# One scan instruction in place of a copy and seven additions in the routing table of two expert layers

**Trace summary.** How to read it: one execution, slowest core, us unless ns; L and a number is a source line. 1 busy time by engine, 2 the same in 40 slices (tenths; PEclk the granted TensorE clock), 3 DMA queues, 4 the chain that set the end, 5 groups by cost and what they waited for, 6 DMA issues and landing times. The chain is left out here.

```text
span 1441.8 us, 25141 instructions
## 1 busy us (share of the span) xinstructions
PE 1115.3 (77%) x8340; PEld 716.9 (50%) x8349; DVE 888.5 (62%) x2941; ACT 695.1 (48%) x1263; POOL 560.6 (39%) x716
## 2 busy tenths in 40 slices
PE   8886777778198362499827999859964999879998
PEld 3322222236188352499815777624322677644545
DVE  3599889986456555355478888544664778750100
ACT  2785456644044211122246888627644888632221
POOL 6288879863634316333443222020016655100000
PEclk9899999999589765699959999969985999989999
DMA  2996000001422206111120000020000000020000
GB/s 59 181 214 109 0 0 1 0 1 41 154 62 57 88 1 214 47 46 47 31 71 2 3 2 2 2 46 0 1 10 0 2 3 3 3 83 1 15 0 15
DMA packets 80455, 58.31 MB, mean 40 GB/s; under 512 B 14043, under 2 KB 69221, under 8 KB 80326
## 3 DMA queue, kind: packets, MB, share of 16 engines
q1 hardware_dynamic: 74630, 45.20, 13.9%
q0 software_dynamic: 4544, 9.38, 1.9%
q10 hardware_dynamic: 1152, 2.10, 0.4%
HBM read 28.13 MB, written 28.52 MB: 39 GB/s over the span
## 5 line engine op out<-in xcount | busy, mean ns | idle before, releaser
L654 PE MATMUL bank<-hC,ident 128*128 128x512 f32 x256 | 135.4, 654 | 48.8 <-POOL hC L939 46.8
L939 POOL TENSOR_TENSOR hC<-h,Cs 128x1024 f32<-128x1024 f32 x64 | 150.6, 2353 | 50.1 <-DVE h L838 49.9
L838 DVE TENSOR_TENSOR_SCAN h<-bank,state,dBx 128x512 f32<-128x512 f32 x128 | 157.3, 1270 | 3.5 <-POOL dBx L932 1.5
L1314 POOL DMA_INDIRECT moe_answers<-moe_yw,moe_xg x78 | 83.1, 1066 | 139.9 <-DVE moe_yw L1491 82.1
L2339 DVE CUSTOM_DVE_ANT_0 decay_below<-bank,decay_q_mask 128x256 bf16<-128x256 f32 x256 | 97.5, 419 | 19.9 <-PE bank L2152 19.2
L2339 DVE CUSTOM_DVE_ANT_0 window_below<-bank,window_q_mask 128x192 bf16<-128x192 f32 x256 | 80.5, 353 | 40.3 <-PE bank L2152 38.5
L654 PEld LDWEIGHTS bank<-hC,ident 128*128 128x128 f32 x256 | 47.3, 202 | 112.3 <-POOL hC L939 71.4
L751 ACT ACTIVATE bank<-dt,A 128x512 f32<-128x512 f32 x128 | 83.2, 683 | 28.4 <-DVE h L838 27.2
L2279 ACT ACTIVATE decay_pb<-bank 128x512 f32<-128x512 f32 x128 | 76.2, 598 | 34.0 <-PE bank L2167 33.4
L1385 PE MATMUL bank<-moe_xgT,moe_wac 128*128 128x128 f32 x624 | 87.1, 285 | 6.5 <-issue 4.1
L1400 PE MATMUL bank<-moe_wd,moe_hT 128*128 x624 | 83.1, 278 | 5.5 <-DVE moe_hT L1478 2.6
(11 more groups left out here) (465 smaller groups left out, 2845.9 us busy)
## 6 DMA issues: line engine op xcount, KB each, us to landing
moe_slots<-blank SPq DMA_DIRECT2D x16, 1040.0 KB, 15.9
moe_xg<-moe_slots SPq DMA_DIRECT2D x78, 65.0 KB, 1.8
moe_wa<-in_moe_w SPq DMA_DIRECT2D x2, 2048.0 KB
moe_back<-moe_answers SPq DMA_DIRECT2D x8, 256.0 KB, 5.4
moe_back<-moe_answers ACTq DMA_DIRECT2D x8, 256.0 KB, 6.0
moe_wu<-in_moe_wu SPq DMA_DIRECT2D x1, 2048.0 KB
deep_w<-in_deep_w SPq DMA_DIRECT2D x3, 512.0 KB, 5.1
moe_answers<-moe_yw,moe_xg POOLq DMA_INDIRECT x78
```

The lines of the kernel that those rows point to most:

```text
L654: last = nc.tensor.matmul(sum_bank(hh)[:], k.ident[:], hC[:, u % 2, hh, :], start=(n == 0), stop=(n == NS - 1))
L838: v.tensor_tensor_scan(h[:, u % 2, hh, :], decay_bank(u, hh)[:], dBx[:, u % 2, hh, :], state[:, n, hh:hh + 1], ALU.mult, ALU.add).then_inc ...
L939: g.tensor_tensor(hC[:, u % 2], h[:, u % 2], Cs[:, u % 2, None, :].to_broadcast([P, H, CW]), ALU.mult).then_inc(q_hC, 1)
L1314: nc.gpsimd.indirect_dma_start(answers, bass.IndirectOffsetOnAxis(index, 0), yw[:, i % NY, :], None)\
```

**Timings so far.**

| what | value |
|---|---|
| median of three runs | 1440.54 us (1438.91 to 1444.34) |
| the profiled execution's own time; its span | 1443.5 us; 1441.8 us |
| TensorE matmuls busy | 1115.3 us (77%) |
| VectorE busy | 888.5 us (62%), 2941 instructions |
| GpSimd busy | 560.6 us (39%) |
| mean granted TensorE clock | 0.892 |
| scan instruction of the Mamba layer (L838), 128x512 | 1270 ns each |
| 600 to 712 us, tiles of `moe1`: TensorE busy; granted clock | 107.02 of 112.00 us; 0.99 |

**Reference program.**

```python
def _L1_ffn_ref(x, router_w, w_gate, w_up, w_down):
    xf = x.reshape(-1, D)
    scores = jax.nn.softmax(xf @ router_w.T, axis=-1)
    topk_scores, topk_ids = jax.lax.top_k(scores, TOP_K)          # TOP_K = 2 of 8
    topk_scores = topk_scores / topk_scores.sum(-1, keepdims=True)
    cw = (jax.nn.one_hot(topk_ids, N_EXPERTS) * topk_scores[..., None]).sum(1)
    def body(acc, inputs):
        wg, wu, wd, w = inputs
        h = jax.nn.silu(xf @ wg) * (xf @ wu)
        return acc + w[:, None] * (h @ wd), None
    ...
x = x + _L0_ffn_ref(_layernorm(x, axis=-1), ...)   # moe0: relu(x @ w1 + b1) @ w2 + b2, top 2 of 8
x = x + _L1_attn_ref(_layernorm(x, axis=-1), ...)
x = x + _L1_ffn_ref(_layernorm(x, axis=-1), ...)   # moe1
```

**Patch.** The running sum `ends` over the eight counts in `tiles` was a copy of the first column and seven additions of one column each, every one of them a `step`. It is now one scan along the eight columns: the state starts at 0, is multiplied by 1 and has the next count added. `k.ones` is a 128x128 tile of ones that the kernel had already. Both expert layers run this code.

```diff
@@ -1443,9 +1443,7 @@
                 step(v.tensor_scalar(base[:, 0:T], k.step[:, 0:T], float(P), None, ALU.mult))
                 step(v.tensor_tensor(over[:], per_tile(total), base[:, None, 0:T].to_broadcast([P, E, T]), ALU.is_gt))
                 step(v.tensor_reduce(tiles[:], over[:], AX.X, ALU.add))
-                step(v.tensor_copy(ends[:, 0:1], tiles[:, 0:1]))
-                for e in range(1, E):
-                    step(v.tensor_tensor(ends[:, e:e + 1], ends[:, e - 1:e], tiles[:, e:e + 1], ALU.add))
+                step(v.tensor_tensor_scan(ends[:], k.ones[:, 0:E], tiles[:], 0.0, ALU.mult, ALU.add))
                 at = k.step[:, 0:NT]
                 step(v.tensor_tensor(past[:], every(ends, NT), at[:, :, None].to_broadcast([P, NT, E]), ALU.is_le))
```

**After the run.** Change in run time: -0.27%.

The changed kernel took 1437.23 us (median of 20 runs, 1434.36 to 1439.74) against 1440.49 us of the kernel before (20 runs, 1438.24 to 1444.34): a ratio of 0.9973, 95% interval 0.9965 to 0.9982, or 3.3 us. The span of the profiled execution fell from 1441.8 to 1437.2 us. Later comparisons, further down, did not show this gain again: neither the same pair of kernels on chip 15, nor the scan in one layer alone on chip 1. Which chip the first comparison ran on is not on record.

A forecast was written before the change was run, and what follows sets the result against it. Table and scatters must both end before each expert layer's first tile; the first layer gains nothing, the second at most 4.6 of 7.4 us. About 4 us less gave 1436.5 us, range 1432.5 to 1441.5.

The forecast's parts named there:

- One scan takes about one step: Running sum, both layers: one scan takes 0.5 to 1.05 us, so the table comes about 3.8 and 7.4 us earlier.
- Nothing in the first layer: First expert layer: its load waits for the scatters (393.82; the table would have allowed 392.17), so no gain.
- the table's remaining instructions take 5.6 us: Second layer, behind the running sum: beside the scatters they take 5.6 us, as in the first layer, against 4.1 before.
- its load is possible near 590: Second layer's first load: the table ends near 588 and allows the load near 590, just ahead of the scatters' bound.
- the 4.6 at which the scatters were to stop it: Second layer's first load: the scatters allow at most 4.6 us of the table's 7.4 us to be gained.
- The scatters' own bound: Second layer: last scatter's start, 588.53, plus the first layer's lag of 2.44 us allows the load at 590.97.
- about 4 us: Whole kernel: the second layer's earlier start moves the end by this much, as TensorE is busy nearly throughout behind it.
- The wait between steps as a fixed price of the kernel: Old running sum: 4.3 and 8.4 us pass in the two layers, all but one copy's 0.153 us being waits.
- longer waits beside the scatters: Table's steps: such waits could leave nothing of the gain, near 1440.5 us; no separate chance given.

**Why the prediction was right in its time, and where it failed.**

- **The main cause.** The kernel became 3.3 us faster (1440.49 to 1437.23 us) because the first tile of the second expert layer could start earlier. That tile is loaded when VectorE's table of tiles is ready and the last of GpSimd's scatters, the indirect DMAs that bring the rows into the experts' order, has landed. In the first pair of traces the table came last, the load 7.05 us after the last scatter had started, and the scan brought TensorE's first transpose from 21.86 to 18.57 us after the expert counts, 3.29 us; the 844.2 us behind it stayed. That a late table costs the kernel time was shown by doing the old chain, the copy and the seven additions, three times over in that layer: the load came 6.8 us later than with one chain (23.32 against 16.55 us after the counts, one trace each on one chip), and the kernel took 1441.36 against 1436.77 us, 4.6 us more (2.6 to 6.3 by the interval), so most of the delay and not all of it.
- **One scan takes about one step, 0.5 to 1.05 us, so that the running sum gets 3.8 and 7.4 us shorter: right.** It took 0.4 and 1.1 us; the sums became 3.9 and 7.3 us shorter. The prediction put all but one copy's 0.153 us of the old 8.4 us down to waits, though its eight instructions themselves take 1.3 us; nothing in the forecast hangs on that.
- **Nothing in the first layer, which waits for its scatters: right.** Its load follows the last scatter's start by 2.44 us in both traces. With the scan in that layer alone the ratio was 1.0000 (0.9987 to 1.0012), and even two more chains of eight steps there cost nothing that is clear of zero (ratio 1.0008, 0.9997 to 1.0020).
- **In the second layer the table's remaining instructions take 5.6 us and its load is possible near 590, just ahead of the scatters: a mis-sized term.** They took 7.1 us beside the scatters in that trace, and reading the table took 3.0 us where 1.9 was put in. The sum became 7.3 us shorter and the instructions ahead of it 0.4 us, 3.1 and 1.1 us were given back, so the load gained 3.56 us and not the 4.6 at which the scatters were to stop it. That the load's measured start, 590.83, is near the forecast 590 is luck: that trace was 1.2 us ahead at the counts already. The scatters' own bound was 0.4 to 0.7 us off as well, since in the second layer a load that waits for them follows the last one by 2.8 to 3.1 us and not by 2.44. Of "about 4 us" 3.3 were measured, in the range.
- **The wait between steps as a fixed price of the kernel: the step that failed.** The prediction took 8.4 us for eight steps from one trace and treated it as given; it feared longer waits beside the scatters, not that the old chain's own could be shorter. With the old chain in the second layer three later traces have 4.29, 3.53 and 3.45 us there. The scatters then already end later than the table, and the scan gains nothing: the same pair of kernels measured again gave 0.9999 (0.9988 to 1.0009). The kernel before took 1436.97, 1436.02 and 1436.77 us in these later comparisons, on three chips, against 1440.49 in the first, while the changed kernel took 1436.78 against 1437.23. The 3.4 us by which the first transpose came later in the first trace of the kernel before than in the repeat (21.86 against 18.43) is most of the difference between 1440.49 and 1436.02. The gain that was forecast so held for the comparison whose own trace it was read from, and would have missed in the repeat.
- **What stays open.** Why the steps waited longer in the first comparison is not settled. Both of its traces show it, so it was not the old chain alone: from the counts to the running sum the second layer took 5.5 us before and 5.2 us after the change, against 2.6 to 4.3 us in the eight later traces, and the 7.1 us of the remaining instructions are the longest of all. Whether it was the chip or the session can't be told, since which chip it ran on isn't known. The attribution of its 3.3 us rests on one trace of either kernel; the repeat and the three chains show that a late table costs time of this size, not that it was late in every one of the 20 runs.

**What to carry to other kernels.**

A chain of dependent tiny instructions beside another engine's DMA work has a price that varies from trace to trace, here 3.5 to 8.5 us for the same eight steps in one layer; take it from several traces before counting on it. Find which of two strands ends last and by how much: shortening one pays only down to the other. Here the old table's last instruction started 5.1 us after the last scatter in one trace and 0.9 to 3.5 us ahead of it in three others, and that decided between a gain of 0.27% and none. The scan was slower in none of the comparisons (ratios 0.9973 and 0.9999 in both layers, 0.9997 and 1.0000 in one alone), and it makes it less likely that the table comes late.

**What the runs showed of the hardware that was not expected.**

The waits between VectorE's dependent steps come in sizes, and the sizes come from a fixed spacing. In the kernel with the copy and the seven additions done three times over in the second layer, one addition after the other started 0.2 us apart at the end, 4.4 us after the last scatter had started (five in 0.94 us). While scatters were being sent, many started about 0.7, 1.2 or 1.4 us apart, each still recorded as 158 to 169 ns:

```profile
575.84 0.16 DVE L1449 TENSOR_TENSOR moe_ends<-moe_ends,moe_tiles 128x1 f32<-128x1 f32 x1
576.31 0.96 POOL L1195 DMA_INDIRECT moe_slots<-moe_rows,moe_slot  x1 [0.30 <-issue]
577.04 0.16 DVE L1449 TENSOR_TENSOR moe_ends<-moe_ends,moe_tiles 128x1 f32<-128x1 f32 x1 [1.04 <-DVE moe_ends L1449]
...
577.75 0.16 DVE L1449 TENSOR_TENSOR moe_ends<-moe_ends,moe_tiles 128x1 f32<-128x1 f32 x1 [0.54 <-DVE moe_ends L1449]
578.45 0.35 DVE L1449 TENSOR_TENSOR moe_ends<-moe_ends,moe_tiles 128x1 f32<-128x1 f32 x2 [0.54 <-DVE moe_ends L1449]
...
579.15 0.16 DVE L1449 TENSOR_TENSOR moe_ends<-moe_ends,moe_tiles 128x1 f32<-128x1 f32 x1 [0.34 <-DVE moe_ends L1449]
...
580.54 0.15 DVE L1447 COPY moe_ends<-moe_tiles 128x1 f32<-128x1 f32 x1 [1.24 <-DVE moe_ends L1449]
```

The instructions that waited start at 577.04, 577.75, 578.45, 579.15 and 580.54: one or two times 0.70 us apart, and the 1.2 us are 1.4 less the 0.2 of an addition that did not wait. The kernel before has the same spacing, up to 4.6 us after its last scatter's start at 588.53, as far behind a scatter as such a wait stands in any of the ten traces:

```profile
589.62 0.48 DVE L1450 TENSOR_TENSOR moe_past<-moe_ends,step 128x312 f32<-128x312 f32 x1 [0.55 <-DVE moe_ends L1448]
590.33 0.48 DVE L1451 TENSOR_TENSOR moe_used<-moe_past,moe_tiles 128x312 f32<-128x312 f32 x1 [0.23 <-DVE moe_past L1450]
591.02 0.48 DVE L1452 TENSOR_REDUCE moe_who<-moe_past 128x39 f32<-128x312 f32 x1 [0.21 <-DVE moe_used L1451]
591.72 0.48 DVE L1453 TENSOR_REDUCE moe_gone<-moe_used 128x39 f32<-128x312 f32 x1 [0.22 <-DVE moe_who L1452]
...
593.12 0.20 DVE L1456 SCALAR_TENSOR_TENSOR moe_base<-moe_who,moe_left 128x39 f32<-128x39 f32 x1 [0.47 <-DVE moe_left L1455]
```

In the second layer of all ten traces the instructions of the routing and the table that waited 0.15 to 2 us keep to such a spacing, 0.70 to 0.71 us, within 0.05 us. The 8.45 us of the first trace are twelve of these intervals for eight steps. The traces with shorter chains have the same spacing, but more steps in them pass without a wait, scatters or not: with the scan in the first layer alone, five additions of the second layer followed each other in 0.93 us while scatters were being sent.

The trace tells the price only as idle time ahead of an instruction, never as its duration. The Trainium skill, "Perfetto Trace Analysis", section "DVE / Act Engine Instruction", says that the recorded bar of a VectorE instruction begins when it starts to execute and ends with the write's acknowledgement, so that a wait ahead of that lies outside the bar; the additions' durations, which stay within 158 to 169 ns, agree.

What makes a step wait, and what sets the 0.70 us, was not separated. A reduction of a single input waited as well, 1.13 us in the changed kernel (at 579.28), so it is not only instructions with two inputs. The Trainium skill, "SBUF — State Buffer", section "Who interferes with whom", says that VectorE instructions with two SBUF inputs contend with GpSimd instructions that read SBUF, and that on trn2 a reduction never does; by that rule alone the reduction's 1.13 us is not explained. The scatters themselves kept their pace of about 1.26 us in all traces, so waits that end on a spacing of 0.70 us do not end at a fixed distance behind a scatter either. No run here tells a port from a late semaphore.
